# Third layer's feed-forward block, one range at a time instead of two

### What does this kernel compute?

```python
e = leaky_relu(a_src[src] + a_dst[dst], 0.2)          # 8 heads
ee = exp(e - segment_max(e, dst)[dst])
agg = segment_sum(h[src] * (ee / segment_sum(ee, dst)[dst])[:, :, None], dst)
out = layer_norm(agg + xn @ W_res + bias, ln2_g, ln2_b)     # 256 features
ff = gelu_tanh(out @ ffn_w1 + ffn_b1) @ ffn_w2 + ffn_b2     # 256 -> 1024 -> 256
x = layer_norm(x + out + ff)
```

### What does the change do?

The feed-forward products go range by range. A range's eight up chunks (128 columns each) go in one macro step, two at each of the four places, and its down products in the next step. Its sum comes in the step after, and the scaling of two outputs one step after the second sum. Buffers `o_t` and `g` hold one range each instead of a duo, and the waits on them count ranges. In the table of steps, a range's up step is four after the step in which it is ready, and no longer waits for the other range of its duo.

```diff
-for k in range(DUOS):
-    UP_FIRST[k] = max(ready_macro(duo_ranks(k)[-1]) + 4, UP_FIRST[k - 1] + 4 if k else 0)
-UP_AT = {M + a: (k, a) for k, M in UP_FIRST.items() for a in range(2)}
-DOWN_AT = {UP_FIRST[i // 2] + 2 + i % 2: i for i in range(WINDOWS)}
-SUM_AT = {M + 1: i for M, i in DOWN_AT.items()}
-OUT_AT = {UP_FIRST[k] + 5: k for k in range(DUOS)}
+for i in range(WINDOWS):
+    UP_FIRST[i] = max(ready_macro(i) + 4, UP_FIRST[i - 1] + 2 if i else 0)
+UP_AT = {M: i for i, M in UP_FIRST.items()}
+DOWN_AT = {M + 1: i for M, i in UP_AT.items()}
+SUM_AT = {M + 2: i for M, i in UP_AT.items()}
+OUT_AT = {UP_FIRST[duo_ranks(k)[-1]] + 3: k for k in range(DUOS)}
...
-            o_t = sb("o_t", [P, 2, KT, 2 * P])
-            g = sb("g", [P, FT, 2 * P])
+            o_t = sb("o_t", [P, 2, KT, P])
+            g = sb("g", [P, FT, P])
...
                     def gelu_part(q):
-                        if k_up is not None:
-                            gelus(k_up, 4 * up_half + q)
+                        if i_up is not None:
+                            gelus(i_up, 2 * q)
+                            gelus(i_up, 2 * q + 1)
...
-                def ups(k, c):
-                    n = len(duo_ranks(k)) * P
+                def ups(i, c):
                     if c == 0:
                         pe.wait_ge(fold_ready, 1)
-                        pe.wait_ge(o_t_ready, duo_ranks(k)[-1] + 1)
-                    if c < 2 and k >= 1:
-                        pe.wait_ge(sum_ready, 2 * k - 1 + c)
+                        pe.wait_ge(o_t_ready, i + 1)
+                        if i >= 1:
+                            pe.wait_ge(sum_ready, i)
                     if c >= 2:
-                        pe.wait_ge(gelu, FT * k + c - 1)
+                        pe.wait_ge(gelu, FT * i + c - 1)
                     for kk in range(KT):
-                        last = X.matmul(psum[:, pair_bank[c % 2], 0:n], w1[:, kk, c * P:(c + 1) * P],
-                                        o_t[:, k % 2, kk, 0:n], start=kk == 0, stop=kk == KT - 1)
+                        last = X.matmul(psum[:, pair_bank[c % 2], 0:P], w1[:, kk, c * P:(c + 1) * P],
+                                        o_t[:, i % 2, kk, :], start=kk == 0, stop=kk == KT - 1)
                     last.then_inc(up, 1)
...
                     def products(q):
-                        if k_up is not None:
-                            ups(k_up, 4 * up_half + q)
+                        if i_up is not None:
+                            ups(i_up, 2 * q)
+                            ups(i_up, 2 * q + 1)
                         if i_down is not None:
                             downs(i_down, q)
```

More of the change, by code:

```diff
@@ L1015, in front_turned, with gelus @@
                     act.wait_ge(o_tr, i + 1)
[L1016 to L1019, removed]
+                    if i >= 2:
+                        act.wait_ge(o_t_used, i - 1)
+                    X.activation(o_t[:, i % 2, :, :], psO.rearrange("p (k n) -> p k n", k=KT), ACT.Copy
                                  ).then_inc(o_t_ready, 1)
-                def gelus(k, c):
-                    n = len(duo_ranks(k)) * P
-                    if k == 0 and c == 0:
+                def gelus(i, c):
+                    if i == 0 and c == 0:
                         act.wait_ge(fold_ready, 1)
[L1026 to L1029, removed]
+                    if c == 0 and i >= 1:
+                        act.wait_ge(down, i)
+                    act.wait_ge(up, FT * i + c + 1)
+                    X.activation(g[:, c, :], psum[:, pair_bank[c % 2], 0:P], ACT.Gelu_apprx_tanh,
                                  bias=fb1[:, c:c + 1]).then_inc(gelu, 1)
@@ L1045, in last_body @@
                     begun, turning = RANK_AFTER.get(M - 1), RANK_AFTER.get(M - 3)
-                    k_up, up_half = UP_AT.get(M, (None, 0))
+                    i_up = UP_AT.get(M)
                     k_out = OUT_AT.get(M)
@@ L1200, in ups @@
                     last.then_inc(up, 1)
                 def downs(i, q):
-                    b, k = i % 2, i // 2
+                    b = i % 2
                     if q == 0:
-                        if b == 0:
-                            pe.wait_ge(gelu, FT * (k + 1))
+                        pe.wait_ge(gelu, FT * (i + 1))
                         for kk in range(KT):
[L1208 to L1212, removed]
+                            last = X.matmul(psum[:, pair_bank[b], kk * P:(kk + 1) * P], o_t[:, b, kk, :],
+                                            diag[:, kk, :], start=kk == 0, stop=False)
+                        last.then_inc(o_t_used, 1)
@@ L1213, in downs @@
                     for c in (2 * q, 2 * q + 1):
-                        last = X.matmul(psum[:, pair_bank[b], 0:F], g[:, c, b * P:(b + 1) * P], w2[:, c, :],
+                        last = X.matmul(psum[:, pair_bank[b], 0:F], g[:, c, :], w2[:, c, :],
                                         start=False, stop=c == FT - 1)
@@ L1222, in body @@
                     turning = RANK_AFTER.get(M - 3) if l == 2 else None
-                    k_up, up_half = UP_AT.get(M, (None, 0)) if l == 2 else (None, 0)
+                    i_up = UP_AT.get(M) if l == 2 else None
                     i_down = DOWN_AT.get(M) if l == 2 else None
```

### Where does the old version spend its time?

One profiled execution on the slowest core, in us unless ns is written; L12 is line 12 of the kernel. 1 busy time (PEld: TensorE's weight loads), 2 busy tenths in 40 slices (PEclk: granted clock), 3 DMA queues, 4 the chain that ended last, 5 costly groups with the idle time before them and its releaser, 6 DMA issues. The chain is left out here.

```text
span 6522.9 us, 133922 instructions
## 1 busy us (share of the span) xinstructions
PE 5056.1 (78%) x31567; PEld 3773.0 (58%) x31567; DVE 4365.1 (67%) x11863; ACT 4205.7 (64%) x8284; POOL 4763.3 (73%) x5032
## 2 busy tenths in 40 slices
PE   6777777777777578887888787867888888888887
PEld 5555555555555455555555555545666666666666
DVE  4666666666666567666666667656777777777675
ACT  4655555555555566666666666655777777777776
POOL 4777777777777577777777777757777777777773
PEclk7888888888888788888888888877998989899899
DMA  7655555555555455555555555544555555555553
GB/s 198 167 148 148 148 151 149 148 148 147 149 151 149 118 149 161 159 158 159 155 155 158 161 159 155 157 129 139 149 151 151 154 150 151 149 152 149 149 151 89
DMA packets 511991, 981.10 MB, mean 150 GB/s; under 512 B 131078, under 2 KB 311087, under 8 KB 511258
## 3 DMA queue, kind: packets, MB, share of 16 engines
q0 software_dynamic: 240240, 675.80, 37.5%
q1 hardware_dynamic: 271018, 296.73, 14.7%
HBM read 924.87 MB, written 47.15 MB: 149 GB/s over the span
## 5 line engine op out<-in xcount | busy, mean ns | idle before, releaser
L885 POOL DMA_INDIRECT gbuf_e<-htab,src_t x4980 | 4734.1, 951 | 1615.4 <-issue 1454.5
L1126 PE MATMUL psum<-gbuf_e,onehot_e 128*128 128x264 f32 (+1 forms) x9960 | 3094.4, 458 | 25.7 <-DVE gbuf_e L1311 23.8
L1126 PEld LDWEIGHTS psum<-gbuf_e,onehot_e 128*128 128x128 f32 x9960 | 2156.8, 226 | 479.7 <-issue 29.6
L1311 DVE TENSOR_TENSOR gbuf_e<-gbuf_e,psum 128x1024 f32<-128x1024 f32 x1248 | 1495.4, 1216 | 206.1 <-ACT psum L925 188.4
L900 ACT ACTIVATE onehot_e<-iota,nd_t 128x128 f32<-128x128 f32 x4992 | 1500.4, 388 | 54.6 <-PE psum L1126 54.1
L1322 DVE TENSOR_TENSOR acc<-acc,psum 128x264 f32 (+1 forms) x2490 | 1062.1, 427 | 596.8 <-PE psum L1126 531.6
L1132 PE MATMUL psum<-ident,alpha_e 128*128 128x128 f32 x312 | 129.3, 414 | 980.1 <-DVE alpha_e L1341 979.9
L1113 PE MATMUL psum<-a_dst,onehot_t_e 128*128 x14976 | 786.6, 170 | 118.1 <-ACT onehot_t_e L919 56.4
L1113 PEld LDWEIGHTS psum<-a_dst,onehot_t_e 128*128 128x128 bf16 x14976 | 697.5, 99 | 244.1 <-issue 140.3
L925 ACT ACTIVATE psum<-dif_e 128x128 f32<-128x128 f32 x312 | 87.1, 279 | 1148.0 <-DVE dif_e L1386 1095.4
L915 ACT ACTIVATE onehot_t_e<-dl_e,pidx 128x2048 bf16<-128x2048 bf16 x312 | 621.4, 1992 | 244.7 <-DMA dl_e<-nd_dram 244.7
(11 more groups left out here) (255 smaller groups left out, 4801.5 us busy)
## 6 DMA issues: line engine op xcount, KB each, us to landing
dl_e<-nd_dram SPq DMA_DIRECT2D x312, 512.0 KB
gbuf_e<-htab,src_t POOLq DMA_INDIRECT x4980
ea_e<-in_ea_b SPq DMA_DIRECT2D x1664, 16.0 KB
link_e<-link_dram SPq DMA_DIRECT2D x312, 64.5 KB
htab<-row_e SPq DMA_DIRECT2D x98, 132.0 KB
link_dram<-link SPq DMA_DIRECT2D x13, 516.0 KB, 7.3
htab<-acc SPq DMA_DIRECT2D x25, 264.0 KB
own_row_e<-htab SPq DMA_DIRECT2D x49, 132.0 KB
```

The costliest lines, as they stand in the source:

```text
L885: pool.indirect_dma_start(out=gbuf[:, M % SLOTS, t, 0:ROW], out_offset=None, in_=d["htab"][l], in_offset=bass.IndirectOffsetOnAxis(ap=m["s ...
L1126: last = X.matmul(psM[:, step % banks, 0:W], onehot[:, M % 2, t + j, :], gbuf[:, M % SLOTS, t + j, :], start=j == 0, stop=j == J - 1)
L1311: V.tensor_tensor(rows, rows, exP[:, t, :].unsqueeze(3).to_broadcast([P, 4, H, C]), ALU.mult).then_inc(weighted, 1)
```

### How long did it take before?

| | |
|---|---|
| time, median of 3 (lowest to highest) | 6526.99 us (6525.01 to 6529.5) |
| profiled execution: its own time / span | 6524.61 us / 6522.9 us |
| busy share: TensorE matmul, VectorE, ScalarE, GpSimd | 78%, 67%, 64%, 73% |
| mean granted TensorE clock | 0.843 of full speed |
| last gather starts at (us from the span's start) | 6439.52 us |

### What did the forecast say?

Compute, slightly slower than GpSimd's gathers, was taken to bound the third layer. Shorter pairs saved some 30 us, the gathers' floor took back part, the drain saved about 5 us: 6500 us, between 6477 and 6532.

### Did it help?

About level: a run takes 0.18% less time than it did.

| | before | changed |
|---|---|---|
| time, median of 22 runs each (lowest to highest) | 6526.22 us (6521.23 to 6537.91) | 6515.46 us (6510.86 to 6520.2) |
| ratio, 95% interval | | 0.9982 (0.9976 to 0.9988) |
| span of the profiled execution | 6522.9 us | 6516.0 us |

The changed kernel is 0.18% faster, some 11 us. A second comparison, in another set of runs, gave 0.9988 (0.9979 to 0.9997).

What follows compares the result with a forecast made beforehand.

Steps and rivals of the forecast that it cites:

- the term that was to carry it: Third layer: an up and down step pair falls from 41.1 to 40.5 us, some 30 us less over 49 ranges.
- The step that failed: Third layer: compute trails the gathers, so their floor takes back only part of the some 30 us gain.
- the gathers' floor: GpSimd's row gathers in the third layer: 39.8 us a pair of steps, which compute can hardly push.
- The 17.4 us: GpSimd in the third layer: read as waiting for TensorE, 17.4 us in 1,800 us.
- The 83 us between the last gather and the end: End of the kernel: 83 us left after the last gather starts, read as compute trailing the gathers.
- The four steps read in the kernel before: Third layer's compute chain: steps of 21.86, 22.39, 18.18 and 19.76 us, together 82.2 us, slower than the gathers.
- Twice as many up products of half the width: TensorE's up products: 0.45 us for 128 columns against 0.88 us for 256, so twice as many cost the same.
- Steps with up products: Third layer: every up step looks like the first one read, without square roots or output scaling, at 21.9 us.
- steps with down products: Third layer: between 18.18 and 19.76 us, put at 18.6 us because the layer-norm sums move out.
- The strongest way to be slower: Up steps: store wait and second GELU add 1 us each, ending at 6555 us; slower had chance 0.16.
- the second GELU of each place: Up steps: the second GELU of each quarter holds TensorE; part of the 1 us an up step.
- 5 were forecast: Drain: one down product set and one up set less remain, about 5 us saved.

### Why was the prediction wrong?

The prediction was 6500 us, 26 us less than before; the measured change is 11 us less. Compute did become shorter, but almost nothing of that reached the time. The direction came out right by luck: the term that was to carry it, 30 us from shorter steps, gave next to nothing.

**The main cause: GpSimd's gathers set the pace of the third layer, before and after.** In each macro step (16 tiles of 128 edges) GpSimd gathers 16 times, and a gather with the pause that goes with it costs 0.952 + 0.305 us, so a step can't be shorter than 20.11 us on average. The mean macro step was 20.11 us before and 20.10 us after the change, and the layer's 1660 gathers took 2085.6 us before, which is 1.257 us for each. With two of 16 gathers left out in both kernels, the same change made the kernel 44 us faster (6496.32 to 6452.17 us), and its mean step fell from 19.95 to 19.63 us. The 19.95 us also say how close it was: with fewer gathers in the way, the kernel before ran only 0.16 us a step faster.

**The step that failed** is the sentence that the gathers' floor, put at 39.8 us for a pair of steps, takes back only part of the gain, since compute trails the gathers. The forecast let a pair go from 41.1 to 40.5 us, 30 us over 49 ranges; the average pair took 40.2 us before and after. Three readings under it were off.

- The floor was 40.2 us a pair. The 17.4 us in which GpSimd seemed to wait for TensorE came in 57 pieces of 0.3 us, the pause that goes with every gather. So GpSimd had no true wait, and those 17.4 us belonged to the floor.
- The 83 us between the last gather and the end were taken for a backlog that faster compute could work off. They are not one: if compute were slower than the gathers, GpSimd would in time have had to wait for one of its three buffers, and it didn't. Over the steady steps the use of a step's rows in the kernel before began between 1.8 and 10.4 us after that step's last gather had ended, and 1.8 us is as close as it came in the changed kernel too. The rest of the 83 us is two macro steps that have to follow the last gather, and the drain, the work behind the last step.
- The four steps read in the kernel before, 82.2 us, were longer than four average steps, 4 × 20.11 = 80.4 us. Lighter steps elsewhere in the stage took as little as 16.2 us and let compute catch up.

The Trainium skill, "Perfetto Trace Analysis", section "DMA Instruction — SWDGE (GPSIMD)", says that the profiled end of such an instruction is the end of descriptor generation, not of the data's movement. The trace agrees in that the rows of a step were used no sooner than 1.8 us after its last gather had ended in the profile. In its section "What 'DMA-bound' means" it counts an issuing engine whose track is solid with DMA slices as a bound of its own. The trace agrees, if slices of 0.95 us with 0.3 us between them count as solid: they set the pace while all DMA queues together kept the 16 DMA engines 52% busy.

**What was right, and by how much.** Twice as many up products of half the width cost TensorE almost the same: 232.3 us after, 220.3 before. Steps with up products, where the sum didn't wait for a store, were put at 21.9 us, and one took 21.50; steps with down products were put at 18.6 us, and two took 17.17 and 16.38. So compute became shorter by more than forecast. With the gathers out of the way and four output buffers, which take the wait for the store away, the mean step fell from 19.95 to 19.35 us, 56 us over some 94 steps from the first up step on, where 30 us were forecast. With that wait in it, it fell by 0.32 us, or 30 us: that this is the forecast's number is luck, as the forecast left the wait out.

**The strongest way to be slower** had two parts: the sums of a new pair wait for the store of the last one, and the second GELU of each place holds TensorE; 1 us on each up step was to end at 6555 us, though 49 such steps on top of 6500 us give 6549. The first part came: 15 sums waited 23.0 us. It cost 30 us where compute set the pace (6452.17 us, and 6422.37 us with four output buffers), and nothing that could be measured with all gathers: with four buffers VectorE's wait for the store vanished and its wait for gathered rows grew from 20.7 to 43.8 us. The second did not come: the up products' idle time behind a GELU was 2.7 us in the whole run, 3.5 us before.

**Where the 11 us come from** is not shown by an experiment. By the traces, most of them come after the last gather: from there to the end it takes 77.7 and 76.9 us in two profiles of the changed kernel, 83.4 us in the one of the kernel before, about 6 us less; 5 were forecast. Which part of this stretch it is stays open. With the last four ranges put back by two steps, so that one up and one down set more come late, the stretch was 79.8 us, only 2 to 3 us more, and the time did not move measurably. That move lengthened the work behind the last step by 10 to 12 us and shortened the two steps ahead of it by 7 to 10 us, so it says little about the difference between the two kernels. What lies between 6 and 11 us is not explained: the gathers' stretch alone differs by 5.5 us among five profiles with all gathers (2082.7 to 2088.2 us), and the second comparison gave 7 us in all.

### What carries over to other kernels?

Before pricing a shorter compute chain, work out what the engine that feeds it needs in a step, its fixed pauses included, and compare that with the mean step of the whole stage, not with a few steps. Look at the longest wait as well as the total: waits that never exceed the pause between two instructions are that pause. And where a feeder sets the pace, neither a shorter chain nor a new wait in it need show in the time; leaving out some of the feeder's work is a cheap test of what the chain would be worth.

### What did the runs show of the hardware?

A gather of 128 rows cost GpSimd the same in every kernel: 950 to 953 ns busy and some 0.3 us until the next one where no buffer had to be waited for, with 14 or 16 in a step.

A longer idle stretch of TensorE was followed by slower matmuls. In an up step of the changed kernel in which it stood idle for 3.12 us, a group of eight matmuls with the one-hot matrices right after took 3.28 us, and the mean granted clock there was 0.63, partly the lower level (1.2 GHz); in the next up step, after 1.27 us, they took 2.00 us at 1.00 (2.4 GHz).

Most of the time from the scaling of two outputs to their landed store was order, not transfer. The outputs of one pair in the changed kernel were scaled at 5388.7 us, but SyncE issued their stores only at 5398.0 us: in its program they stand behind the loads of the next step, and the first of these waited until 5395.8 us for ScalarE's one-hot tables. The stores landed at 5403.6 us, 4.47 us after the second one was issued. Over 21 pairs of the changed kernel (4600 to 6400 us) the stores were issued 6.7 to 10.9 us after the scaling had ended. Whether issuing them ahead of the loads would do as well as four buffers was not tried, nor whether the 512 KB broadcast load issued 2.2 us before them slowed them.
